# A graph-attention layer on one core: the chain from ranks to slots rebuilt, products two steps later, the second half of A-transposed stored without waiting for slots

## The chip, the cores and the metric

One Trainium2 chip, one core of it. The metric is the device time of one launch in microseconds (us). Engines are called PE (TensorE), DVE (VectorE), ACT (ScalarE), POOL (GpSimd) and SP (SyncE, which here only issues DMAs).

## The reference, cut to what matters

x is 2048x128, adj (A below) 2048x2048, W 128x128, a 1x256, all f32.

```python
h = jnp.maximum(_layernorm(x, axis=-1), 0.0)
XW = jnp.matmul(h, W)
s_col = jnp.matmul(XW, a[0, :128])
s_row = jnp.matmul(XW, a[0, 128:])
Z1 = leaky_relu(s_row[:, None] + s_col[None, :], negative_slope=0.01)
den = jnp.exp(Z1)
num = jnp.matmul(A, den)
att = jnp.where(num != 0, den / jnp.where(num != 0, num, 1.0), 0.0)
return x + jnp.matmul(A, jnp.matmul(att, XW))
```

den[k, j] depends only on s_row[k] + s_col[j], and the leaky relu has a single kink. The kernel uses that.

## The kernel before, in words

**The idea.** Nodes are sorted by their column score (ranks). Columns of den are taken in 16 blocks of 128 in sorted order. For one block, a row k of den lies wholly on one side of the kink, or, for the rows that "belong" to that block, crosses it. Rows that lie wholly on one side are summed in advance per block ("carries": 32 rows of A-transposed weighted and summed). So the product A den for one block needs only its own members' rows of A-transposed plus two carry rows. These are packed into *slots* of 126 member rows and 2 carry rows. There are S = 32 slots for each half of the columns of A-transposed (h = 0, 1, 1024 columns each), so 64 steps g.

**Stage 1, load and turn (from 0 us).** SP loads the 16 row tiles of A (1 MB each) into `ring`, four tiles deep (L230 to L235); tile r + 4 is asked for when PE has turned tile r. PE turns a tile with 16 transposes (`turn_adj`, L354), ACT copies the four PSUM banks to `big` (`copy_turned`, L582), and PE may turn a group only when ACT has copied that group of the tile before. Half 0 of A-transposed is complete when tiles 0 to 7 are copied, half 1 when all 16 are. SP stores half 0 to DRAM (`adj_t[0]`, 8 pieces of 1 MB, L242), after all loads in its queue.

**Stage 2, ranks (beside stage 1).** DVE compares each tile's scores with all later ones (L751) and its ties in its own tile (L756), through a four-deep buffer `compared`; PE counts the results after stated tiles (`COUNTS_AFTER`, `count_later`, L424), and DVE's comparison t waits for count t - 4. ACT computes the exponentials after tile 8 and exp of the broadcast row after tile 9 (L598 to L614). POOL multiplies all of `table` (XW) by the weights in one instruction (L299) and stores it (L302).

**Stage 3, from ranks to slots.** DVE finds each node's block and its place in it: L775 to L777 block bounds, PE L446, membership L789/L790, PE prefix counts in f32 (L450, L451), DVE running totals over tiles (L808 to L818), places (L821 to L825), slot numbers (L830 to L850) with comparisons against `iota_chunk`. PE computes the carries of half 0 (`carries`, 128 matmuls, L459), sorts weights and node numbers with one-hot matrices (L473; the one-hot from 16 POOL instructions, L306), and picks for every slot row the node number and two coefficients (L481: 16 pairs of f32 matmuls, from `pick_row`, DVE L854, and `pick_step`, DVE L856). Then it broadcasts the sorted weights (L490) and finishes the carries of half 1 (48 + 80 matmuls). ACT stores the carries (L621). Tiles 14 and 15 of A are turned inside this chain (L447, L452).

**Stage 4, slots and products.** For each step g: POOL gathers 128 rows of 4 KB from `adj_t[h]` by `slot_idx` into one of 8 half slots (`gather`, L314; not before slot g - 8 has been used), ACT makes the 128x128 piece of den (`den`, L631, with `slot_gp` and `slot_np` as scale and bias, DEN_LEAD = 6 steps ahead), PE multiplies (`slots`, L496, two chunks of 512 columns into one of two PSUM pairs, not before DVE has added step g - 2), DVE adds the result into `big` (`add`, L885). When a block is complete, DVE scales (L902), ACT inverts (L647, L649, L651), DVE multiplies (`att`, L910), and PE makes its product with XW (`product`, L511), LAG = 3 steps after the scaling. In half 0 a block is finished every two steps from step 16 on, in half 1 every step from 48 on:

```python
def scale_step(e):
    return 2 * e + T if e < T else S + e
def att_step(e):
    return scale_step(e) + 2
def product_step(e):
    return scale_step(e) + LAG
```

SP stores half 1 in this stage, piece k only when 2k slots are done (L247 to L251), and then reloads tiles of A-transposed into the used parts of `big` (L253), in one queue.

**Stage 5, the final products.** 128 matmuls with the reloaded A-transposed (`final`, L532), with the products left over from the loop put between them, transposes, the sum with x, and the store.

Of the kernel before, what the change touches and what calls it, by code (L numbers as in the profile page):

```python
# [21 lines left out]
P = 128  # L22
# [8 lines left out]


def build_gnn(nc, x, adj, w, a, out):
# [18 lines left out]
    COUNTS_AFTER = {7: (0, 1), 8: (2,), 9: (3, 4), 10: (5, 6), 11: (7, 8), 12: (9, 10), 13: (11, 12, 13, 14)}  # L52
    EXPS_AFTER = 8
# [5 lines left out]
    DEN_LEAD = 6  # L59
# [4 lines left out]
    LAG = 3  # L64
# [17 lines left out]
    with ExitStack() as ctx:  # L82
# [6 lines left out]
        adj_t = [nc.dram_tensor(f"adj_t{h}", (N + 2 * T, H), F32, kind="Internal").ap() for h in range(2)]  # L89
        adj_t_rows = [v[0:N, :].rearrange("(t p) i -> p t i", p=P) for v in adj_t]  # L90
# [4 lines left out]
        big = sb("big", [P, T, N])  # L95
        ring = sb("ring", [P, RING, N])
# [6 lines left out]
        half_slots = [ring[:, k // 2, k % 2 * H:(k % 2 + 1) * H] for k in range(HALF_RING)]  # L103
# [3 lines left out]
        pick_row = reg_w[:, :].rearrange("p (t r) -> p t r", r=P)  # L107
# [9 lines left out]
        def temp(*shape):  # L117
# [18 lines left out]
        iota_chunk = sb("iota_chunk", [P, T])  # L136
        node = sb("node", [P, T])
        prow = sb("prow", [P, 1])
        row_flag = sb("row_flag", [P, 4])
        a_t = sb("a_t", [P, 2])  # L140
# [13 lines left out]
        lo = sb("lo", [P, T])  # L154
        slot_idx = sb("slot_idx", [P, S], U32)
        slot_gp = sb("slot_gp", [P, S])
        slot_np = sb("slot_np", [P, S])
# [4 lines left out]
        before, after, iota_row, w_rep = [den_now[:, 4 + k, :] for k in range(4)]  # L162
# [3 lines left out]
        member = temp(T, T)  # L166
        member_flat = member.rearrange("p a b -> p (a b)")
# [4 lines left out]
        wide = temp(S, T)  # L172

        in_step = reg_sq[:, 0:T * S].rearrange("p (t s) -> p t s", s=S)
        pick_step = reg_sq[:, T * S:4 * T * S].rearrange("p (t n) -> p t n", n=3 * S)

# [3 lines left out]
        sort_in = reg_sq[:, 3 * T * S:4 * T * S].rearrange("p (t n) -> p t n", n=2 * T)  # L180
# [5 lines left out]
        TOTAL = (PAD + T) * T  # L186
        totals = [reg_sq[:, k * TOTAL:(k + 1) * TOTAL].rearrange("p (t b) -> p t b", b=T) for k in range(2)]
        tied = den_now[:, 0, :].bitcast(BF16)

        carry_sb = [half_slots[HALF_RING - 2 + h][:, 0:Q] for h in range(2)]  # L190
        sum_t = [big[:, T - 1, 0:H], ring[:, 3, 0:H]]
        att_sum = row_bc[:, :].rearrange("p (t f) -> p t f", f=P)
        x_again = ring[:, 0, :].rearrange("p (t f) -> p t f", f=P)
# [32 lines left out]
        def _(sp):  # L226
# [3 lines left out]
            for r in range(T):  # L230
                s = r % RING
                if r >= RING:

                    sp.wait_ge(adj_turned, (r - RING + 1) * C)
                sp.dma_start(ring[:, s, :], adj[r * P:(r + 1) * P, :]).then_inc(ld_adj[s], 16)  # L235

            def store_piece(h, k):
                t = k * PIECE_T
                sp.dma_start(adj_t_rows[h][:, t:t + PIECE_T, :],
                             big[:, t:t + PIECE_T, h * H:(h + 1) * H]).then_inc(adj_t_stored[h], 16)  # L240
# [12 lines left out]
            def reload(h, t):  # L253
                sp.dma_start(big[:, t, h * H:(h + 1) * H],
                             adj_t[h][t * P:(t + 1) * P, :]).then_inc(reloaded[h][t], 16)
# [21 lines left out]
        def _(pool):  # L277
# [8 lines left out]
            nc.gpsimd.affine_select(out=after, in_=ones[:], compare_op=ALU.is_gt, fill=0.0, base=0,  # L286
                                    pattern=[[-1, P]], channel_multiplier=1).then_inc(tri_ok, 1)
            for t, base, step, mult in ((iota_row, 0, 1, 0), (iota_step, 0, 1, 0), (iota_tile, 0, P, 0),
                                        (iota_chunk, R, R, 0), (iota_one, 1, 1, 0), (node, 0, P, 1), (prow, 0, 0, 1)):
# [9 lines left out]
            nc.gpsimd.tensor_tensor(table[:, :, 0:FO], table[:, :, 0:FO],  # L299
                                    w_nat[:].unsqueeze(2).broadcast_to((P, T, FO)), ALU.mult).then_inc(xw_scaled, 1)  # L300
            pool.wait_ge(xw_scaled, 1)
            pool.dma_start(xw_dram.rearrange("(t p) f -> p t f", p=P), table[:, :, 0:FO]).then_inc(xw_stored, 16)  # L302

            pool.wait_ge(lo_ok, 1)
# [9 lines left out]
            def gather(g):  # L314
# [4 lines left out]
                if g == HALF_RING - 1:  # L319

                    pool.wait_ge(carry_stored[1], 64)
                if g == S:
                    pool.wait_ge(adj_t_stored[1], 16 * PIECES)
# [4 lines left out]
            pool.wait_ge(xw_stored, 16)  # L328
            pool.wait_ge(node_sorted_ok, 1)
            pool.wait_ge(adj_turned, T * C)  # L330
            pool.wait_ge(slots_ok, 1)
            pool.wait_ge(carry_stored[0], 64)
            pool.wait_ge(adj_t_stored[0], 16 * PIECES)
            for g in range(STEPS):
                gather(g)
                if g >= HALF_RING and g % 2 == 0 and g < HALF_RING + 2 * T:
                    gather_xw((g - HALF_RING) // 2)

        @block.tensor
        def _(pe):  # L340
# [80 lines left out]
            for r in range(4, 7):  # L421
                turn_adj(r)

            def count_later(t):  # L424

                pe.wait_ge(compared_ok, t + 1)
                for b in range(t + 1, T):
# [3 lines left out]


# [5 lines left out]
            for r in range(7, T - 2):  # L438
# [5 lines left out]
            pe.wait_ge(tri_ok, 9)  # L444
            pe.wait_ge(bound_in_ok, 1)
            nc.tensor.matmul(ps[:, 1, 0:T], ones[:], bound_in, start=True, stop=True).then_inc(bound_done, 1)  # L446
            turn_adj(T - 2)  # L447

            pe.wait_ge(weights_ok, 1)
            nc.tensor.matmul(ps[:, 2, 0:T * T], before, member_flat, start=True, stop=True)  # L450
            nc.tensor.matmul(ps[:, 3, 0:T * T], ones[:], member_flat, start=True, stop=True).then_inc(prefix_done, 1)  # L451
            turn_adj(T - 1)  # L452

            def carries(h, bank, tiles):

# [516 lines left out]
```

## Time and profile before

| | us |
|---|---|
| median of 3 runs | 367.44 (365.55 to 368.42) |
| the profiled execution: its device time | 367.79 |
| its span in the trace | 366.3 |
| granted clock of PE, mean over the span | 0.981 |

The profile is of one execution. Its span runs from the first instruction to the last; 1.5 us of the device time lie outside it. Times of rows are us from the start of the span, unless marked ns. A matmul in f32 appears as two instructions (x4 is one slot or one product of two chunks). The order of work is written out by hand: each engine's program is in the order of its lines, and engines meet at semaphores only.

### The profile page before, as it was taken

How to read it: one execution, taken by the hardware profiler on the slowest of the kernel's cores; microseconds unless marked ns; L12 is line 12 of the kernel's file. 1: busy time of each engine (PE TensorE's matmuls, PEld its weight loads, DVE VectorE, ACT ScalarE, POOL GpSimd, SP SyncE). 2: the span in 40 equal slices, each digit the busy share in tenths (PEclk: the TensorE clock that was granted, in tenths of full speed). 3: DMA queues.
4: the chain of work that ended last, by engine and by line, in shares of the span. 5: the costliest groups of instructions: out<-in, count | busy, mean ns of one | idle time of the engine just before them, and what ended most of it. 6: DMA issues, size and time to landing. Idle time of an engine off the chain costs nothing.

```text
span 366.3 us, 4404 instructions
## 1 busy us (share of the span) xinstructions
PE 318.6 (87%) x1391; PEld 165.1 (45%) x1391; DVE 230.9 (63%) x344; ACT 180.1 (49%) x251; POOL 108.0 (29%) x116
## 2 busy tenths in 40 slices
PE   6999985989599767888878788788999999998995
PEld 2897875768233222333333233333433334444442
DVE  2979799865057546778686877879999981001001
ACT  1528993302232219756667575469998880010100
POOL 2000142802467745566552433434300000000000
PEclk9899997999989999999999999999999999999999
DMA  7965999991979999986777777773694831110011
GB/s 260 425 242 190 412 399 412 416 369 26 341 269 382 420 420 378 348 326 248 259 272 229 242 250 240 242 229 139 237 370 132 272 115 57 57 57 2 0 57 57
DMA packets 24986, 89.74 MB, mean 245 GB/s; under 512 B 2562, under 2 KB 4996, under 8 KB 22916
## 3 DMA queue, kind: packets, MB, share of 16 engines
q1 hardware_dynamic: 14580, 53.55, 38.6%
q0 software_dynamic: 10000, 35.66, 28.1%
q10 hardware_dynamic: 384, 0.26, 0.2%
q8 instruction: 11, 0.18, 0.2%
q14 instruction: 11, 0.09, 0.1%
HBM read 70.32 MB, written 19.14 MB: 244 GB/s over the span
## 4 chain that ended last, share of the span: by engine, by line
PE 65%; DVE 18%; issue 7%; DMA 5%; DVEq 3%; ACTq 1%; ACT 0%; SPq 0%
PE ps L508 19%; PE ps L519 16%; PE ps L539 15%; DVE big L910 6%; PE ps L350 4%; PE ps L459 3%; DMA ring<-adj_t,slot_idx 3%; DVEq L887 2%; DVE reg_w L751 2%; DVE den_now L756 2%; DMA reg_w<-in_x 2%; DVE reg_sq L751 1%; DVE big L893 1%; DVE reg_w L713 1%; PE ps L481 1%
## 5 line engine op out<-in xcount | busy, mean ns | idle before, releaser
L508 PE MATMUL ps<-ring,den_now 128*128 128x512 f32 x256 | 119.2, 604 | 11.6 <-issue 6.9
L893 DVE SCALAR_TENSOR_TENSOR big<-big,goes_on,ps 128x1024 f32 x64 | 81.8, 1278 | 56.3 <-PE ps L508 55.9
L324 POOL DMA_INDIRECT ring<-adj_t,slot_idx x64 | 67.6, 1057 | 99.3 <-PE ps L508 73.3
L508 PEld LDWEIGHTS ps<-ring,den_now 128*128 128x128 f32 x256 | 47.7, 192 | 77.6 <-issue 73.2
L519 PE MATMUL ps<-big,table 128*128 128x512 f32 x128 | 62.5, 610 | 18.7 <-DVE big L910 18.5
L539 PE MATMUL ps<-big,row_bc 128*128 128x512 f32 x128 | 56.3, 594 | 2.0 <-DVE row_bc L917 1.3
L647 ACT ACTIVATE reg_sq<-big 128x1024 f32<-128x1024 f32 x32 | 33.7, 1054 | 35.8 <-DVE big L910 23.4
L637 ACT ACTIVATE den_now<-reg_w,slot_np,slot_gp 128x128 f32 x64 | 31.0, 487 | 35.8 <-PE ps L508 24.9
L519 PEld LDWEIGHTS ps<-big,table 128*128 128x128 f32 x128 | 22.1, 189 | 58.2 <-issue 48.7
L902 DVE SCALAR_TENSOR_TENSOR reg_n<-row_bc,w_inv,big 128x1024 f32<-128x1024 f32 x32 | 41.0, 1282 | 1.5
L586 ACT COPY big<-ps 128x512 f32<-128x512 f32 x64 | 32.8, 624 | 17.2 <-PE ps L350 17.2
L910 DVE TENSOR_TENSOR big<-reg_n,reg_sq 128x1024 f32<-128x1024 f32 x32 | 39.0, 1219 | 1.0 <-ACT reg_sq L651 1.0
L539 PEld LDWEIGHTS ps<-big,row_bc 128*128 128x128 f32 x128 | 24.0, 190 | 31.7 <-issue 30.1
L649 ACT ACTIVATE reg_sq<-reg_sq,eps_col 128x1024 f32<-128x1024 f32 x32 | 36.7, 1148 | 1.0
L350 PE MATMUL ps<-ident,ring 128*128 128x128 f32 x256 | 33.0, 285 | 2.1 <-ACT big L586 2.0
L651 ACT ACTIVATE reg_sq<-reg_sq 128x1024 f32<-128x1024 f32 x32 | 33.8, 1057 | 1.0
L350 PEld LDWEIGHTS ps<-ident,ring 128*128 128x128 f32 x256 | 30.2, 148 | 3.8 <-issue 2.4
L310 POOL DMA_INDIRECT table<-xw_dram,node_sorted x16 | 22.1, 1382 | 4.9 <-issue 4.9
L949 DVE TENSOR_TENSOR ring<-ps,ring 128x512 f32<-128x512 f32 x4 | 2.8, 692 | 28.0 <-PE ps L550 28.0
L917 DVE TENSOR_TENSOR row_bc<-ps,p_nat 128x1024 f32<-128x1024 f32 x2 | 2.4, 1222 | 28.0 <-PE ps L528 28.0
L678 ACT COPY ring<-ps 128x512 f32<-128x512 f32 x4 | 2.3, 586 | 35.3 <-PE ps L539 35.3
L459 PE MATMUL ps<-big,reg_n 128*32 128x256 f32 x256 | 14.4, 380 | 0.0
(168 smaller groups left out, 199.3 us busy)
## 6 DMA issues: line engine op xcount, KB each, us to landing
ring<-in_adj SPq DMA_DIRECT2D x16, 1024.0 KB, 7.6
adj_t<-big SPq DMA_DIRECT2D x16, 1024.0 KB, 13.8
big<-adj_t SPq DMA_DIRECT2D x32, 512.0 KB, 4.7
xw_dram<-table POOLq DMA_DIRECT2D x1, 1024.0 KB, 11.8
ring<-adj_t,slot_idx POOLq DMA_INDIRECT x64, 6.1
out<-ring SPq DMA_DIRECT2D x4, 256.0 KB, 2.3
adj_t<-ring ACTq DMA_DIRECT2D x8, 32.0 KB, 4.8
table<-xw_dram,node_sorted POOLq DMA_INDIRECT x16, 10.6
```

What stands on the lines that cost most here:

```text
L324: nc.gpsimd.indirect_dma_start(out=half_slots[k], out_offset=None, in_=adj_t[h], in_offset=bass.IndirectOffsetOnAxis(ap=slot_idx[:, s:s + ...
L350: last = nc.tensor.transpose(ps[:, C + g, k * P:(k + 1) * P], ring[:, r % RING, t * P:(t + 1) * P], ident[:])
L508: nc.tensor.matmul(ps[:, b + c, :], den_now[:, k, :], half_slots[k][:, c * CH:(c + 1) * CH], start=True, stop=True).then_inc(num_done, 1)
L519: nc.tensor.matmul(ps[:, C + h * HC + c, :], table[:, J, 0:FO], big[:, J, h * H + c * CH:h * H + (c + 1) * CH], start=(J == 0), stop=(J == ...
L539: last = nc.tensor.matmul(ps[:, c, :], att_sum[:, t, :], big[:, t, c * CH:(c + 1) * CH], start=(t == 0), stop=(t == T - 1))
L586: nc.scalar.copy(big[:, g * G:(g + 1) * G, r * P:(r + 1) * P], ps[:, C + g, :].rearrange("p (k i) -> p k i", k=G)).then_inc(adj_sb, 1)
L647: nc.scalar.activation(sq, big[:, J, h * H:(h + 1) * H], ACT.Square).then_inc(squared, 1)
L649: nc.scalar.activation(sq, sq, ACT.Ln, bias=eps_col[:, 1:2]).then_inc(logged, 1)
L651: nc.scalar.activation(sq, sq, ACT.Exp, scale=-1.0).then_inc(recip_ok, 1)
L893: V.scalar_tensor_tensor(out=part, in0=part, scalar=goes_on[:, s:s + 1], in1=ps[:, b:b + HC, :].rearrange("p b n -> p (b n)"), op0=ALU.mul ...
L902: V.scalar_tensor_tensor(out=scaled[e % 2], in0=row_bc[:, h * H:(h + 1) * H], scalar=w_inv[:, J:J + 1], in1=big[:, J, h * H:(h + 1) * H], ...
L910: V.tensor_tensor(big[:, J, h * H:(h + 1) * H], scaled[e % 2], squares[e % 2], ALU.mult).then_inc(att_ok, 1)
```

## The change

In words, stage by stage:

- **Rows of A-transposed are two elements longer** (`HX = H + 2`, 4104 instead of 4096 bytes). The two extra columns hold each node's two coefficients (ACT writes them to `big`, four small instructions), so a gathered row brings its own, and ACT's `den` takes scale and bias from the gathered row. So `den(g)` now waits for gather g; DEN_LEAD goes from 6 to 3. A row of zeros is put ahead of the matrix for the empty slot rows, and the carry rows get their constants (four small DMAs on ACT's queue at the start).
- **XW is stored unscaled**, by SP after half 0; ACT scales each gathered tile (`scale_xw`). The POOL multiplication L299 is gone.
- **Ranks**: ties in the own tile are now counted with one comparison against `before`, the other comparison is 128 columns shorter, and counts start after tile 5. The exponentials move from after tile 8 to after tile 5, the row's from after 9 to after 12.
- **From ranks to slots**: the one-hot of the sort is made by ACT (16 Squares and one Relu, 128x2048) instead of POOL; membership is bf16; prefix and block totals come from bf16 matmuls (1 + 15 and 16); DVE's totals and chunk comparisons are replaced by divisions with a rounding constant; the pick is 32 bf16 matmuls of 32 columns.
- **Moved**: tile 13 is turned after the bounds, tile 14 after the broadcast of the weights, tile 15 after slot 2; the carries of half 1 after slots 5 to 12, two tiles each. POOL's first gathers wait for the ring slot they write, not for the last tile.
- **Half 1 of A-transposed is stored without waiting for slots**, and products come 5 steps after the scaling (`LAG = 5`).

The diff, cut to its core:

```diff
-    COUNTS_AFTER = {7: (0, 1), 8: (2,), 9: (3, 4), 10: (5, 6), 11: (7, 8), 12: (9, 10), 13: (11, 12, 13, 14)}
-    EXPS_AFTER = 8
+    COUNTS_AFTER = {5: (0,), 6: (1,), 7: (2,), 8: (3,), 9: (4, 5), 10: (6,), 11: (7, 8), 12: (9, 10, 11, 12, 13, 14, 15)}
+    EXPS_AFTER = 5
+    ROW_EXP_AFTER = 12
-    DEN_LEAD = 6
+    DEN_LEAD = 3
-    LAG = 3
+    LAG = 5
+    XW_LEAD = 9
+    HX = H + 2
+    H1_TURN = {2: T - 1}
+    H1_CARRIES = {5 + k: (2 * k, 2 * k + 1) for k in range(T // 2)}
+    H1_CARRIES_AT = 14
...
# SP
             sp.wait_ge(adj_sb, T // 2 * C)
+            sp.wait_ge(values_ok, 4)
             for k in range(PIECES):
                 store_piece(0, k)
+            sp.wait_ge(xw_sb, XW_BANKS)
+            sp.dma_start(xw_dram.rearrange("(t p) f -> p t f", p=P), table[:, :, 0:FO]).then_inc(xw_stored, 16)
             sp.wait_ge(adj_sb, T * C)
             for k in range(PIECES):
-                if k:
-                    sp.wait_ge(num_done, 2 * k * HC)
                 store_piece(1, k)
...
# POOL
-            nc.gpsimd.tensor_tensor(table[:, :, 0:FO], table[:, :, 0:FO],
-                                    w_nat[:].unsqueeze(2).broadcast_to((P, T, FO)), ALU.mult).then_inc(xw_scaled, 1)
-            pool.dma_start(xw_dram.rearrange("(t p) f -> p t f", p=P), table[:, :, 0:FO]).then_inc(xw_stored, 16)
-            for t in range(T):
-                nc.gpsimd.tensor_scalar(lo_hot[:, t, :], iota_row, lo[:, t:t + 1], None,
-                                        ALU.is_equal).then_inc(lo_hot_ok, 1)
+            for k, v in enumerate((w_nat, node)):
+                nc.gpsimd.tensor_tensor(sort_in[:, :, k * T:(k + 1) * T], wide[:, 0:T, :],
+                                        v[:].unsqueeze(2).broadcast_to((P, T, T)), ALU.mult).then_inc(sort_in_ok, 1)
...
                     pool.wait_ge(num_done, (g - HALF_RING + 1) * HC)
-                if g == HALF_RING - 1:
+                else:
+                    pool.wait_ge(adj_turned, (T - RING + k // 2 + 1) * C)
+                if g == S:
                     pool.wait_ge(carry_stored[1], 64)
...
# PE
+            for t in range(T):
+                last = nc.tensor.matmul(ps[:, 3, 0:T], ones_wide, member[:, t, :], start=(t == 0), stop=(t == T - 1))
+            nc.tensor.matmul(ps[:, 2, 0:T * T], before_short, member[:, :, :], start=True, stop=False,
+                             skip_group_check=True)
+            for d in range(1, T):
+                last = nc.tensor.matmul(ps[:, 2, d * T:T * T], ones_wide, member[:, 0:T - d, :],
+                                        start=False, stop=(d == T - 1), skip_group_check=True)
...
-            carries(1, 6, range(0, 6))
-            pe.wait_ge(pick_ok, 3)
+            pe.wait_ge(pick_ok, 4)
             for t in range(T):
-                last = nc.tensor.matmul(ps[:, 3, 0:3 * S], pick_row[:, t, :], pick_step[:, t, :],
+                for k, v in enumerate((pick_lo, pick_hi)):
+                    last = nc.tensor.matmul(ps[:, 3, 0:S], pick_row[:, t, :], v[:, t, :],
...
-            carries(1, 6, range(6, T))
+            turn_adj(T - 2)
...
             for g in range(STEPS):
                 slots(g)
+                if g in H1_TURN:
+                    turn_adj(H1_TURN[g])
+                if g in H1_CARRIES:
+                    pe.wait_ge(adj_sb, T * C)
+                    carries(1, 6, H1_CARRIES[g])
...
# ACT
+            for t in range(T):
+                nc.scalar.activation(lo_hot[:, t, :], iota_low, ACT.Square,
+                                     bias=minus_lo[:, t:t + 1]).then_inc(lo_square_ok, 1)
+            nc.scalar.activation(lo_hot[:, :, :], lo_hot[:, :, :], ACT.Relu, scale=-1.0,
+                                 bias=ones[:, 0:1]).then_inc(lo_hot_ok, 1)
+            copy_turned(T - 3)
             store_carries(0, 0)
...
+                act.wait_ge(gathered[k], 16 * (g // HALF_RING + 1))
                 nc.scalar.activation(den_now[:, k, :], w_bc[:, bass.ds(J * P, P)], ACT.Relu,
-                                     bias=slot_np[:, s:s + 1], scale=slot_gp[:, s:s + 1]).then_inc(den_ok, 1)
+                                     bias=half_slots[k][:, H + 1:HX], scale=half_slots[k][:, H:H + 1]).then_inc(den_ok, 1)
+            def scale_xw(J):
+                act.wait_ge(xw_gathered[J], 16)
+                nc.scalar.mul(table[:, J, 0:FO], table[:, J, 0:FO], w_sorted[:, J:J + 1]).then_inc(xw_ok, 1)
...
             for g in range(DEN_LEAD):
                 den(g)
+            copy_turned(T - 2)
             for g in range(STEPS):
                 if g + DEN_LEAD < STEPS:
                     den(g + DEN_LEAD)
+                if g in H1_TURN:
+                    copy_turned(H1_TURN[g])
+                if g == H1_CARRIES_AT:
+                    store_carries(1, 6)
+                if g == T - 1:
+                    act.wait_ge(carry_stored[1], 64)
+                if g >= XW_LEAD and (g - XW_LEAD) % 2 == 0 and g < XW_LEAD + 2 * T:
+                    scale_xw((g - XW_LEAD) // 2)
...
# DVE (the places; 27 instructions between the prefix counts and in_step become 16)
+            link(V.tensor_scalar(own_steps, ps[:, 3, 0:T], 1.0 / R, (R - 1) / (2.0 * R), ALU.mult, ALU.add))
+            link(V.tensor_scalar(own_steps, own_steps, MAGIC, None, ALU.add))
+            link(V.tensor_scalar(own_steps, own_steps, MAGIC, 1.0, ALU.subtract, ALU.max))
...
+            V.tensor_scalar(pick_lo, in_step, prow_one[:, 0:1], None, ALU.mult).then_inc(pick_ok, 1)
+            V.tensor_tensor(pick_hi, in_step, by_tile(iota_tile[:], S), ALU.mult).then_inc(pick_ok, 1)
+            for k in range(2):
+                half = slice(k * T // 2, (k + 1) * T // 2)
+                V.tensor_tensor(pick_row[:, half, :], by_tile(place[:, half], P), by_block(iota_row, T // 2),
+                                ALU.is_equal).then_inc(pick_ok, 1)
```

## Rows read from the trace of the kernel before

**Rows 1.** The page: the chain of waits, shares of the span by engine

```profile
PE 65%; DVE 18%; issue 7%; DMA 5%; DVEq 3%; ACTq 1%; ACT 0%; SPq 0%
```

**Rows 2.** Stretches: us, engines busy (instructions), granted clock, DMA share, GB/s

```profile
56.00:66.00 10.00, 5.98 (x27) 5.47 (x28) 8.44 (x34) 2.95 (x6) 4.31 (x6) 0.66 1.02 418
66.00:76.00 10.00, 10.00 (x156) 6.82 (x155) 8.98 (x28) 2.43 (x5) 6.25 (x11) 1.00 1.03 416
80.00:84.00 4.00, 2.47 (x35) 1.73 (x28) 3.96 (x8) 0.00 (x0) 0.00 (x0) 1.00 0.38 147
130.00:140.00 10.00, 6.80 (x15) 2.13 (x13) 5.38 (x5) 2.68 (x4) 4.89 (x6) 1.00 1.03 420
150.00:160.00 10.00, 7.88 (x19) 3.15 (x18) 8.36 (x8) 5.80 (x8) 6.75 (x6) 1.00 0.99 357
160.00:180.00 20.00, 16.82 (x39) 6.79 (x38) 15.07 (x13) 13.07 (x16) 12.09 (x10) 1.00 0.73 266
```

**Rows 3.** The timeline, ranks: start, length, engine, instruction, [idle before]

```profile
32.07 7.94 ACT L586 COPY big<-ps 128x512 f32<-128x512 f32 x16
39.40 1.81 DVE L751 TENSOR_SCALAR_CACHE_REDUCE reg_w<-reg_n,c_nat 128x1536 bf16<-128x1536 f32 x1 [2.57 <-PE ps L428]
44.57 3.62 POOL L299 TENSOR_TENSOR table<-table,w_nat 128x2048 f32<-128x2048 f32 x1
44.75 3.58 DVE L756 SCALAR_TENSOR_TENSOR den_now<-reg_n,c_nat,den_now 128x128 bf16<-128x128 f32 x1
51.31 10.44 SPq L239 DMA_DIRECT2D adj_t<-big  x7
57.65 0.34 DVE L756 SCALAR_TENSOR_TENSOR den_now<-reg_n,c_nat,den_now 128x128 bf16<-128x128 f32 x1
```

**Rows 4.** The chain that ended last, from ranks to slots: start, length, what

```profile
0.86 6.18 DMA reg_w<-in_x
...
67.78 7.04 PE ps L459 x128
74.83 3.70 PE ps L473 x32
78.62 2.29 DVE reg_w L854
80.91 1.82 DVE reg_sq L856 x3
82.78 3.81 PE ps L481 x32
86.59 3.60 PE ps L490 x32
90.19 4.50 PE ps L459 x80
...
98.55 10.70 PE ps L508 x20
...
134.60 1.96 PE ps L508 x4
```

**Rows 5.** The same chain in half 0 (repeats every 6.46 us, 16 products)

```profile
231.82 1.73 PE ps L508 x4
...
234.96 1.23 DVE big L910
236.32 1.96 PE ps L519 x4
```

**Rows 6.** The same chain in half 1, and the first final product

```profile
293.15 1.72 PE ps L508 x4
...
297.50 7.11 PE ps L539 x16
```

**Rows 7.** The page: a group of instructions, and a DMA issue with its median us to landing

```profile
L637 ACT ACTIVATE den_now<-reg_w,slot_np,slot_gp 128x128 f32 x64 | 31.0, 487 | 35.8 <-PE ps L508 24.9
...
ring<-adj_t,slot_idx POOLq DMA_INDIRECT x64, 6.1
```

More of the change, by code:

```diff
@@ L161, in build_gnn @@
         den_now = sb("den_now", [P, HALF_RING, P])
[L162 removed]
+        iota_low, iota_row, before, w_rep = [den_now[:, 4 + k, :] for k in range(4)]
         bound_in = temp(T)
         member_ext = temp(T, T + 1)
[L166 to L167 removed]
+        member = temp(T, T // 2).rearrange("p a b -> p (a b)").bitcast(BF16).rearrange("p (a b) -> p a b", b=T)
         carry_w = temp(T, 2 * T)
@@ L285, in _ @@
                                     pattern=[[1, P]], channel_multiplier=-1).then_inc(tri_ok, 1)
[L286 to L289, printed above, removed]
+            for t, base, step, mult in ((iota_row, 0, 1, 0), (iota_low, -P, 1, 0), (iota_step, 0, 1, 0),
+                                        (iota_tile, 0, P, 0), (iota_one, 1, 1, 0), (node, 0, P, 1), (prow, 0, 0, 1),
+                                        (prow_one, 1, 0, 1)):
                 nc.gpsimd.iota(t[:, :], pattern=[[step, t.shape[1]]], base=base, channel_multiplier=mult,
@@ L437, in _ @@
             nc.tensor.matmul(ps[:, 1, 0:1], ones[0:1, :], top[:], start=True, stop=True).then_inc(top_spread, 1)
-            for r in range(7, T - 2):
+            for r in range(5, T - 3):
                 turn_adj(r)
@@ L590, in _ @@
             nc.scalar.activation(std, mean_var[:, :, 1], ACT.Sqrt, bias=eps_col[:, 0:1]).then_inc(std_ok, 1)
-            for r in range(4):
+            for r in range(3):
                 copy_turned(r)
+            act.wait_ge(wa_done, 1)
+            act.wait_ge(tri_ok, 9)
+            nc.scalar.copy(before_short, before).then_inc(shorts_ok, 1)
+            nc.scalar.copy(ones_wide, ones[:]).then_inc(shorts_ok, 1)
+            copy_turned(3)
             for c in range(C):
@@ L595, in _, with exponentials @@
                 nc.scalar.copy(row_bc[:, c * CH:(c + 1) * CH], ps[:, (c + 2) % C, :]).then_inc(row_sb, 1)
-            for r in range(4, T):
+            def exponentials():
+                act.wait_ge(top_spread, 1)
+                nc.scalar.mul(shift[:, 0:1], ps[:, 1, 0:1], STEEP).then_inc(shift_ok, 1)
+                nc.scalar.mul(shift[:, 1:2], ps[:, 1, 0:1], -STEEP).then_inc(shift_ok, 1)
+                act.wait_ge(nat_ok, 2)
+                act.wait_ge(shift_ok, 2)
+                nc.scalar.preload_act_table_set("natural_log_exp_and_others")
+                nc.scalar.activation(w_nat[:], c_nat[:], ACT.Exp, scale=STEEP, bias=shift[:, 0:1]).then_inc(exps_ok, 1)
+                nc.scalar.activation(p_nat[:], s_nat[:], ACT.Exp, scale=SLOPE).then_inc(exps_ok, 1)
+                nc.scalar.activation(gp_nat[:], s_nat[:], ACT.Exp, bias=shift[:, 1:2]).then_inc(exps_ok, 1)
+                act.wait_ge(exps_ok, 3)
+                for h in range(2):
+                    nc.scalar.copy(big[:, :, h * HX + H], gp_nat[:]).then_inc(values_ok, 1)
+                    nc.scalar.mul(big[:, :, h * HX + H + 1], p_nat[:], -1.0).then_inc(values_ok, 1)
@@ L597, in _, with row_exponentials @@
+            def row_exponentials():
+                act.wait_ge(row_sb, C)
+                nc.scalar.activation(row_bc[:], row_bc[:], ACT.Exp, scale=STEEP,
+                                     bias=shift[:, 1:2]).then_inc(row_exp_ok, 1)
+            for r in range(4, T - 3):
                 copy_turned(r)
                 if r == EXPS_AFTER:
-                    act.wait_ge(top_spread, 1)
-                    nc.scalar.mul(shift[:, 0:1], ps[:, 1, 0:1], STEEP).then_inc(shift_ok, 1)
-                    nc.scalar.mul(shift[:, 1:2], ps[:, 1, 0:1], -STEEP).then_inc(shift_ok, 1)
@@ L828, in _ @@
[L828 to L834 removed]
+            dve.wait_ge(member_ok, 1)
```

276 lines of the change are left out of this document (123 added, 153 removed).

## The prediction, made before the change had run

> **What bounds the kernel now.** I read the page's chain first, then the same chain in order of time, then busy times and DMA by stretches, then the timeline where a term needed it. PE carries 65% of the chain and DVE 18% [rows 1], but the reason changes by stage.
>
> *Ranks, 27 to 58 us.* DVE compares without a pause but for two holes: 2.57 us waiting for PE's counts at 39.40, and one 128-column instruction that takes 3.58 us instead of the 0.34 of its like, exactly while POOL multiplies `table` for 3.62 us [rows 3]. Beside it ACT copies turned tiles at 7.94 / 4 = 2.0 us a tile [rows 3], and PE may not turn faster.
>
> *Ranks to slots, 58 to 98.55.* From 67.78 on it is one line: carries 7.04, sort 3.70, DVE's pick matrices 2.29 + 1.82, pick 3.81, broadcast 3.60, carries of half 1 4.50, then den, and slot 0 at 98.55 [rows 4]. DMA is full to about 80 + 0.38 x 4 = 81.5 us and then falls off [rows 2].
>
> *Slots 0 to 16.* Slot 16 starts at 134.60, 36.05 us after slot 0 [rows 4]: 2.25 us a slot, where PE alone needs 1.73. In 130 to 140 DMA moves 420 GB/s at a share of 1.03 [rows 2]: DMA bound.
>
> *Half 0, 16 products.* Each pair of slots and its product take 6.46 us. The att multiplication (1.23) starts only after PE has finished the first slot of the pair and DVE has added it; the product waits for att, and PE stands [rows 5]: 3 x 1.73 = 5.19 us of PE work in 6.46. DMA's share is 0.73 [rows 2].
>
> *Half 1.* The period is 3.72, set by DVE's add, scale and att; PE needs 3.44. *End.* From slot 63 at 293.15 to the span's end at 366.3 there are 73.15 us, PE bound, the first final product at 297.50 [rows 6].
>
> **Part 1: ranks.** Taking away POOL's instruction gives 3.24 us (3.58 - 0.34). Counting from tile 5 would take away the 2.57. The shorter comparisons give some 2 us. But the order of ACT becomes the next wait. Tile 4 is copied from 32.07 as before; the exponentials then come after tile 5, with the four writes into `big` an estimated 3.3 us (2.2 before, plus four small ones); so tile 6 is copied at 39.4 and tiles 7 to 12 every 2.0 us, tile 12 ending at 53.7. DVE's comparison t needs count t - 4, which follows tile t + 1 for t up to 8, so DVE runs at ACT's pace and its last comparison ends at about 53.8. Before it was 58.0 (57.65 + 0.34) [rows 3]. I take 4.2 us; 0 to 8 are the ends.
>
> **Part 2: ranks to slots.** After 53.8: bounds 2.4 us, tile 13 and the bf16 counts some 6 (PE's clock stood at 0.66 in this stretch before [rows 2], and it has the same pauses now, so I count these at half rate), then carries, 62 to 69, and sort, to 73. DVE's places (16 instructions for 27) and pick matrices end at 68.7, beside the carries: 2.29 + 1.82 leave the path. The pick goes from 3.81 to an estimated 2 (bf16, 32 columns; 0.5 to 3.8 are its bounds). Slot numbers are there at 75. That the broadcast (3.60) and tile 14 follow puts them beside the gathers, and the 2.8 + 4.50 of half 1's carries go into the slots. The 16 Squares and the Relu on ACT (an estimated 5 us, from 57) lie ahead of tile 13's copy and end at 62, before the sort asks for them.
>
> **Part 3: what is late next.** Gathers need half 0 stored. The stores were issued from 51.31 [rows 3], DMA was full to 81.5, and now 1.05 MB of XW stand behind them, not before: 2.5 us at 416 GB/s. So the stores end at 79.0, and 4 us of part 2's gain are worth nothing. First gather at 79.4; landing 6.1, den 0.49 [rows 7]: slot 0 at 86.0, 12.5 us earlier. Ends: 82 (landing 3, stores earlier) and 91 (part 2 late).
>
> **Part 4: slots 0 to 21.** PE: 21 x 1.73 + 1.75 (tile 15) + 7.04 (carries of half 1) = 45.1. DMA: half 1's stores start at about 93 with all eight pieces queued. If the two queues share 420 GB/s equally, a gather of 0.525 MB takes 2.5 us: 8 early ones at 1.3 and 13 at 2.5 = 43. Before, 2.25 each would be 47.3. New is ACT's wait at step 15 for the carries' store, ahead of the first inversion and all later dens; den is only 3 steps ahead now (behind the wait: dens 19 on, for which PE's slots wait, and DVE's att 0, for which its adds wait). It lands in 4 to 8 us; I add 3.7. Slot 21 at 86.0 + 51 = 137; ends 131 and 143. Tiles 14 and 15 cost ACT 2.0 each, under the gathers' latency.
>
> **Part 5: half 0 with LAG 5.** The product now follows att by three steps, so that wait is gone: 13 pairs remain from slot 21 to slot 47. What is late next? Per pair (20 us of [rows 2] are 3.10 pairs): PE 5.19; DVE 15.07 / 3.10 = 4.87, plus some 0.3 until it sees slot and PE sees its add; ACT 13.07 / 3.10 = 4.2 + up to 0.49 for `scale_xw` = 4.7; POOL 3.9 and its issue. DMA: two gathers, a reload and an XW tile are 1.64 MB: 4.5 us by 266 / 0.73 = 364 GB/s, 4.6 by the 357 of 150 to 160. All lie within 15% of 5.2, half 1's stores still have some 2 MB to go at the start, and den sits behind the gather. I take 5.5 (5.2 to 6.46 are the ends): 71.5. Slot 47 at 208.5, where it was 231.82 + 1.73 = 233.55 [rows 5].
>
> **Part 6: half 1 and the end.** Slot 47 to 63 took 293.15 - 233.55 = 59.6. It stays DVE bound, only the first steps are shorter: 57 (56 to 59.6). LAG gives here nothing and takes something back: five products instead of three are left over behind slot 63, 2 x 1.72 = 3.4, and the last of them has no final product behind it to cover ACT's copy of the sums: 1.0. Tail 73.15 + 4.4 = 77.6.
>
> Sum: 208.5 + 57 + 77.6 = 343.1 of span, + 1.5 outside = 344.6, on the profiled execution's 367.79. The median of the runs lies 0.35 lower: 344.3, rounded **344.5 us**.
>
> **A rule weighed.** The trace has no row of 4104 bytes; the 4096-byte ones move at 420 GB/s at full share [rows 2]. The Trainium skill, "DMA: Bandwidth & Descriptors", section "How a descriptor splits into AXI transactions", says that a piece which does not start on a multiple of 256 bytes reads from the boundary below and spends beats of 32 bytes on bytes that it drops. With a pitch of 4104 nearly every row starts off the boundary; by that page an estimated 132 beats for 128, 3%, and 17 or 18 transactions for 16. By the rule the 55 us in which DMA is full would be 2 to 5 us longer, and A would end at 347 to 349, inside its own range; no run here shows it. My sum holds no such term.
>
> **Rivals.**
>
> *A, as forecast.* 344.5.
>
> *B, stores ahead of gathers.* Eight pieces queue at once. For: DMA was already full beside paced stores. If they are served first, gathers stand for most of 8.4 MB / 420 = 20 us, in which 8 filled slots cover some 14; with dens behind gathers, slot 21 comes 6 to 8 late: 352. Against: later the queue is then empty, so part comes back.
>
> *C, all covers hold.* Slot 21 at 132, period 5.2: 132 + 67.6 + 57 + 77.6 + 1.1 = 335.5. For: no engine alone needs more than 5.2. Against: four are near it.
>
> *D, LAG brings nothing.* Another wait (dens behind gathers, att behind ACT, now with `scale_xw`) holds the period at 6.46: 344.5 + 13 x 0.96 = 357. For: ACT had its waits at att too. Against: it has over 1.5 us free in each pair.
>
> *E, slower: the long rows are cut.* If a row of 4104 bytes moves as 4096 and a piece of 8, each costs one more piece. The load of x is 2048 pieces of 512 bytes in 6.18 us [rows 4], at most 48 ns for one on each of 16 queues. Gathers 8192 and stores 4096 rows make 768 a queue: up to 37 us in a stage that DMA then bounds; six of them delay the first gather. About 30 exposed: 374. It decides from some 31 ns a piece on (24 us, the whole gain). Against: adj's rows of 8 KB move as one.
>
> Chances: A 0.52, B 0.15, C 0.13, D 0.10, E 0.08, something else 0.02. The likeliest one's own range is 338 to 350. For 8 in 10 I take 335 to 357, with part of C and D cut. 1% is about what a measurement of this kernel can tell from no change. Faster by more than that: A to D, less a mishap, 0.88. Slower: most of E, 0.07. Same: 0.05.
>
> **What would show it.** Last comparison near 53.8; no 3.58 us instruction; slot numbers by 76 but the first gather not before 78, waiting for the store; slot 0 at 86; slot 21 near 137 with DMA full; products in half 0 every 5.5 us with no wait of the product (L519) for att (L910), PE over 90% busy there; period 3.72 in half 1; a tail of 77 to 78 us behind slot 63. Wrong I would be if ACT, not the store, held the first slots; if the gathers took over 8 us to land under the stores; or if DMA moved under 300 GB/s at full share.

## The result: slower, 390.4 us for 366.8, and the profile after

| | us |
|---|---|
| before, median of 4 | 366.81 (365.55 to 368.42) |
| changed, median of 4 | 390.43 (388.4 to 391.3) |
| ratio | 1.0633, 95% interval 1.0572 to 1.0695 |
| spans of the profiled executions | 366.3 and 388.8 |
| forecast | 344.5, range 335 to 357 |

The forecast was wrong in sign. An execution over 1.5% above the fastest of its kernel counts as slow, and the medians below leave such ones out, so that runs 3 and 10 stand at 367.3 and 350.5 us where the recorded expectations have 367.7 and 350.9. Where the 22.5 us of span came from is seen best in the starts of DVE's additions (one a slot), which the timeline lists one by one:

| us | add 0 | add 16 | add 21 | add 47 | add 63 | span |
|---|---|---|---|---|---|---|
| before | 101.1 | 136.8 | 153.4 | 237.3 | 296.1 | 366.3 |
| changed | 107.8 | 166.6 | 186.8 | 255.8 | 312.9 | 388.8 |
| stage, changed less before | +6.7 | +23.1 | +3.6 | -14.9 | -1.7 | +5.7 |

The page of the changed kernel: its chain by engine and by line (shares of the span, against [rows 1]), two DMA queues (packets, MB, share of 16 engines' span) and the store of half 0 among the DMA issues. DMA now stands in the chain with 21%, and DVE has fallen from 18% to 3%. The gathers, `ring<-adj_t`, have gone from 3% to 9% of the chain, and `adj_t<-big`, a store, is new in it with 9%.

```profile
PE 60%; DMA 21%; issue 5%; ACT 4%; DVE 3%; SPq 3%; POOL 2%; ACTq 1%; DVEq 0%; POOLq 0%
PE ps L517 22%; PE ps L548 15%; PE ps L528 13%; DMA ring<-adj_t,slot_idx 9%; DMA adj_t<-big 9%; PE ps L355 5%; SPq L249 2%; ACT big L607 2%; POOL ring L328 2%; DMA adj_t<-reg_sq 1%; DVE big L925 1%; DMA den_now<-in_L_gnn_a 1%; PE ps L400 1%; PE ps L409 1%; PE ps L417 1%
...
q1 hardware_dynamic: 16644, 54.63, 44.6%
q0 software_dynamic: 9728, 34.67, 26.7%
...
adj_t<-big SPq DMA_DIRECT2D x16, 1026.0 KB, 26.4
```

Busy time by stretches of the changed kernel; the columns are those of [rows 2]:

```profile
66.00:76.00 10.00, 9.82 (x152) 7.27 (x142) 8.26 (x21) 2.82 (x7) 0.00 (x0) 0.96 1.08 241
...
86.00:96.00 10.00, 0.00 (x0) 0.00 (x0) 0.00 (x0) 0.00 (x0) 0.00 (x0) 0.50 1.11 223
...
136.00:146.00 10.00, 7.01 (x50) 2.56 (x43) 3.48 (x3) 1.48 (x3) 4.42 (x5) 1.00 1.05 308
...
216.00:236.00 20.00, 20.00 (x47) 8.13 (x45) 18.35 (x16) 15.99 (x23) 8.25 (x8) 1.00 0.89 301
```

Look at the last two columns. In 66 to 76 DMA was fully busy before and after, but it moved 416 GB/s then [rows 2] and 241 now. From 86 to 96 no engine has an instruction: all wait for the rest of half 0's stores, which move at 223 GB/s, with nothing beside them but XW's store in pieces of 512 bytes; the 241 of 66 to 76 is the rate of half 0's stores alone. In 136 to 146, with half 1 being stored, it is 308 against 420. In half 0's steady stage the rate is no matter: PE is busy 20.00 of 20, as forecast.

The timeline says what waited, and on what:

```profile
55.84 0.35 DVE L812 SCALAR_TENSOR_TENSOR reg_sq<-reg_n,c_nat,den_now 128x128 bf16<-128x128 f32 x1
...
75.97 0.19 DVE L911 TENSOR_TENSOR slot_idx<-block_of,ps 128x32 uint32<-128x32 f32 x1 [1.29 <-PE ps L488]
...
97.63 1.19 POOL L328 DMA_INDIRECT ring<-adj_t,slot_idx  x1 [36.29 <-DMA adj_t<-big]
```

The last comparison ends at 56.2 (58.0 before [rows 3]; forecast 53.8). The slot numbers are there at 76.2, as forecast (75). But POOL then waits for the store of half 0 until 96.8, where I had put 79.0. The chain in order of time, over the slots, half 0 and half 1 (against [rows 4 to 6]):

```profile
61.27 35.38 DMA adj_t<-big
...
132.79 26.68 DMA ring<-adj_t,slot_idx
...
168.94 5.66 DMA adj_t<-reg_sq
...
234.33 3.67 PE ps L517 x8
238.00 1.72 PE ps L528 x4
239.72 3.46 PE ps L517 x8
...
306.94 1.96 PE ps L517 x4
308.90 1.72 PE ps L528 x4
310.62 3.71 issue
314.33 8.74 PE ps L548 x16
```

A gather stands in the chain for 26.68 us, the carries' store (step 15) for 5.66. Half 0's pair takes 5.3 us (239.72 - 234.33 = 5.39, the mean (255.8 - 186.8) / 13 = 5.31) and PE never stands in it. Behind slot 63 PE stands 3.71 us, and the first final product takes 8.74 us where it took 7.11 [rows 6].

### The profile page after: what moved, and what is told of

It is laid out like the page before. It is cut to its first block, busy times and chain, and to the rows that moved or that the text cites. A ratio compares the mean times of both kernels' runs of the same rounds, so it can differ in the third digit from the quotient of the medians.

```text
span 388.8 us, 4565 instructions
## 1 busy us (share of the span) xinstructions
PE 326.0 (84%) x1435; PEld 168.4 (43%) x1435; DVE 219.1 (56%) x328; ACT 191.2 (49%) x291; POOL 88.8 (23%) x100
## 3 DMA queue, kind: packets, MB, share of 16 engines
q1 hardware_dynamic: 16644, 54.63, 44.6%
## 4 chain that ended last, share of the span: by engine, by line
PE 60%; DMA 21%; issue 5%; ACT 4%; DVE 3%; SPq 3%; POOL 2%; ACTq 1%; DVEq 0%; POOLq 0%
PE ps L517 22%; PE ps L548 15%; PE ps L528 13%; DMA ring<-adj_t,slot_idx 9%; DMA adj_t<-big 9%; PE ps L355 5%; SPq L249 2%; ACT big L607 2%; POOL ring L328 2%; DMA adj_t<-reg_sq 1%; DVE big L925 1%; DMA den_now<-in_L_gnn_a 1%; PE ps L400 1%; PE ps L409 1%; PE ps L417 1%
## 5 line engine op out<-in xcount | busy, mean ns | idle before, releaser
L517 PE MATMUL ps<-ring,den_now 128*128 128x512 f32 x256 | 127.8, 630 | 46.2 <-ACT den_now L683 42.1
L328 POOL DMA_INDIRECT ring<-adj_t,slot_idx x64 | 64.5, 1008 | 128.4 <-PE ps L517 78.2
L683 ACT ACTIVATE den_now<-reg_w,ring 128x128 f32 x64 | 30.9, 487 | 74.1 <-DMA ring<-adj_t,slot_idx 59.8
L548 PE MATMUL ps<-big,row_bc 128*128 128x512 f32 x128 | 57.9, 607 | 5.0 <-issue 3.7
L528 PE MATMUL ps<-big,table 128*128 128x512 f32 x128 | 60.0, 592 | 0.0
L607 ACT COPY big<-ps 128x512 f32<-128x512 f32 x64 | 33.3, 598 | 11.1 <-PE ps L355 10.7
L528 PEld LDWEIGHTS ps<-big,table 128*128 128x128 f32 x128 | 24.2, 189 | 30.8 <-issue 30.8
L355 PE MATMUL ps<-ident,ring 128*128 128x128 f32 x256 | 35.5, 297 | 1.5 <-ACT big L607 1.5
L355 PEld LDWEIGHTS ps<-ident,ring 128*128 128x128 f32 x256 | 32.5, 156 | 3.2 <-issue 3.1
L313 POOL DMA_INDIRECT table<-xw_dram,node_sorted x16 | 20.2, 1261 | 4.9 <-issue 4.9
L468 PE MATMUL ps<-big,reg_n 128*32 128x256 f32 x256 | 16.6, 388 | 0.2 <-issue 0.2
```

The costliest lines, as they stand in the source:

```text
L328: nc.gpsimd.indirect_dma_start(out=half_slots[k], out_offset=None, in_=adj_t[h], in_offset=bass.IndirectOffsetOnAxis(ap=slot_idx[:, s:s + ...
L355: last = nc.tensor.transpose(ps[:, C + g, k * P:(k + 1) * P], ring[:, r % RING, t * P:(t + 1) * P], ident[:])
L517: nc.tensor.matmul(ps[:, b + c, :], den_now[:, k, :], half_slots[k][:, c * CH:(c + 1) * CH], start=True, stop=True).then_inc(num_done, 1)
L528: nc.tensor.matmul(ps[:, C + h * HC + c, :], table[:, J, 0:FO], half_of(h, J, c * CH, CH), start=(J == 0), stop=(J == T - 1), skip_group_c ...
L548: last = nc.tensor.matmul(ps[:, c, :], att_sum[:, t, :], half_of(c // HC, t, c % HC * CH, CH), start=(t == 0), stop=(t == T - 1))
L607: nc.scalar.copy(big[:, g * G:(g + 1) * G, first:first + P], ps[:, C + g, :].rearrange("p (k i) -> p k i", k=G)).then_inc(adj_sb, 1)
```

## The experiments

Times are medians; the kernel before ran beside each group and lay at 366.6 to 367.0. Fifteen kernels ran. The edits are given against the kernel that the name begins with.

**1. Only the pitch, in the kernel before.** Rows of A-transposed in DRAM start every 4104 bytes; what is moved is still 4096.

```diff
-        adj_t = [nc.dram_tensor(f"adj_t{h}", (N + 2 * T, H), F32, kind="Internal").ap() for h in range(2)]
+        adj_t = [nc.dram_tensor(f"adj_t{h}", (N + 2 * T, H + 2), F32, kind="Internal").ap() for h in range(2)]
```

> The kernel before, only the DRAM tensors of A-transposed have a row pitch of 4104 bytes; every row moved is still 4096 bytes (the 8 bytes between are filled with zeros once, near 26 us; the row index is multiplied by the pitch). Theory 1 (rows that start off a boundary are what halves the stores): half 0's stores land near 97 us and not at 81.5, full-share DMA in 60:80 falls from 416 to about 250 GB/s, and with half 1's stores slow too the time is 385 to 395 us. Theory 2 (the longer rows of 4104 bytes, or a row tail of 8 bytes, are the cause, not their start): 367 to 370 us and 416 GB/s as before.

**2. Its control,** the same with `H + 128`, a pitch of 4608.

> The control for the run with 4104: the same edits at a pitch of 4608 bytes, so that every row starts on a multiple of 512. Theory 1 expects 366 to 369 us, 416 GB/s in 60:80. If the way of indexing or the filling of the padding costs anything, it shows here: 370 us or more. Theory 3 (the power-of-two pitch of 4096 itself helps or hurts) would show as a change of the full-share rate either way.

Measured: 405.4 and 411.4 us at 4104, above both expectations, and 367.25 at 4608, a ratio of 1.0017 (0.9992 to 1.0043) to before. The time at 4104 must not be read as the price of the pitch: the filling of the 8-byte gaps, 4160 tiny pieces, cost a good part of it. It is seen in the page's GB/s (40 slices of 10.25 us) as the fall to 53 to 69:

```profile
GB/s 266 407 156 68 53 69 292 355 374 233 241 244 265 391 319 313 311 273 319 345 271 229 294 226 244 251 247 243 177 171 387 130 239 99 51 59 45 0 27 76
```

What can be read is the rate while half 0 is stored, far behind the filling (slices 10 to 13), and in the stretch

```profile
100.00:120.00 20.00, 18.46 (x232) 14.95 (x228) 11.59 (x29) 2.71 (x5) 0.00 (x0) 1.00 1.06 234
```

against the same rows of 4096 bytes at a pitch of 4608:

```profile
60.00:80.00 20.00, 17.04 (x189) 13.45 (x189) 15.92 (x56) 4.77 (x9) 10.57 (x16) 0.83 1.02 416
```

234 GB/s against 416 at the same full share, with not one byte more per row: where the rows lie does it, not their length. The way of indexing and a filling with long pieces cost nothing that the total shows.

**3. The changed kernel with a pitch of 4608** (`(ROWS, HX)` to `(ROWS, H + 128)`; rows of 4104 bytes are still moved).

> The changed kernel, only its DRAM rows have a pitch of 4608 bytes instead of 4104 (filled once; still 4104 bytes are moved per row). Theory 1: stores of half 0 end near 80 us, the first gather is issued near 80 instead of 97.6, the DMA-bound slots get faster, and the time comes to 342 to 352 us, the forecast's. Theory 2 (length of the row): 385 us or more, half 0 landing near 97. Between the two if both start and tail cost.

Measured: 367.3 us, 23.1 less than the changed kernel, level with before (1.0031, 0.9998 to 1.0064) and between its two expectations.

```profile
60.00:80.00 20.00, 18.91 (x256) 15.66 (x257) 16.55 (x53) 9.69 (x24) 1.38 (x2) 0.84 1.02 399
```

In 60 to 80 DMA moves 399 GB/s where the changed kernel moved 247, and the first gather goes out at 85.9. So the pitch is the cause of the whole loss. It does not explain the forecast's missing gain of 22: the first gather came 6.5 us later than forecast (2 MB of padding, some 5 us at 410 GB/s, is moved here and nowhere in the forecast), and add 21 stands at 163.4 where 139 was forecast.

**4. The changed kernel with half 1's stores paced again,** at 4104 (`if k: sp.wait_ge(num_done, 2 * k * HC)` back).

> The changed kernel with half 1's stores paced again by the slots (piece k after 2k slots), the pitch left at 4104. Theory 4 (the eight unpaced pieces starve the gathers; most of the loss is there): slots 5 to 16 no longer wait 3 to 4 us each, 365 to 375 us. Theory 1: the stores take the same DMA time whenever they run, the first gather stays at 97.6 and the time moves by under 6 us: 384 to 391.

**5. Both together.**

> Rows at a pitch of 4608 bytes and half 1's stores paced by the slots again. With the pitch the changed kernel takes 367.7 us; its slots 6 to 16 come 2.9 us apart with DMA full. Theory 4 (unpaced stores starve the gathers): slot 21 at least 6 us earlier, 355 to 362 us. Theory 5 (the gathers and dens are late because the chain of tile 15, den and gather is long, whatever the stores do): 366 to 370 us, or a little slower, as pacing cost 10 us at the pitch of 4104.

Measured: 401.2 us, 10.7 more than without pacing, outside both expectations; and 364.5 at 4608, 2.8 less, between its two expectations. My reading, which these two runs fit but do not show: at the low rate half 1's store is itself what bounds slots 5 to 20, and pacing only delays it; at the full rate pacing leaves the gathers room. Unpaced stores are not what made the change slow.

**6. LAG back at 3** in the changed kernel at 4608 (`LAG = 5` to `LAG = 3`).

> The changed kernel with a pitch of 4608 bytes, and LAG back at 3. The step of the forecast on LAG: 13 to 16 products of half 0 at 6.46 us each instead of 5.27, so 15 to 19 us lost, against 4.4 (as forecast) to 9 us (as the idle time of 3.7 and the low clock behind slot 63 suggest) won back at the end: 374 to 381 us. If LAG brought nothing: 359 to 364.

Measured: 381.5 us, 14.2 more than with 5, a little over the 374 to 381 expected. Between additions 21 and 47 it takes 83.9 us for 69.0.

**7. LAG alone in the kernel before:** 5 in half 0 and 3 in half 1; and **8.** 5 in both.

```diff
-    LAG = 3
+    LAG = 5
-        return scale_step(e) + LAG
+        return scale_step(e) + (LAG if e < T else 3)
```

> The kernel before, with the products of half 0 five steps after the scaling and those of half 1 still three. If the wait of the product for att was what held half 0's period, it goes from 6.46 to 5.2 to 5.5 us and nothing is paid at the end: 349 to 355 us. If another wait takes its place (den, POOL, DMA at a share near 0.9): 362 to 367.

> The kernel before with LAG 5 in both halves; beside 348.25 us with 5 and 3 it prices the two later products of half 1 alone. The forecast's term: 4.4 us, 352.7. With the idle time behind slot 63 that the changed kernel shows (3.7 us, and some 1.9 at the low clock): 357 to 358.

Measured: 348.25 us (0.9483, 0.9464 to 0.9502), just under the 349 to 355 expected, and 355.04, between the 352.7 and the 357 that were put on it. So one constant in half 0 is worth 18.7 us (14.9 of them between additions 21 and 47, 83.9 us for 69.0), and half 1's part of it costs 6.8. The chain of the first of them in half 0, against [rows 5]: no DVE, no wait, slots and products back to back.

```profile
193.89 3.45 PE ps L508 x8
197.34 1.72 PE ps L519 x4
199.05 1.72 PE ps L508 x4
...
200.78 1.95 PE ps L508 x4
202.73 1.72 PE ps L519 x4
204.45 3.45 PE ps L508 x8
```

(two pairs from 193.89 to 204.45: 5.28 each). The first final product waits for DVE's last addition. With 5 and 3 PE stands 0.64 us for it, with 5 in both 3.72, and the final product takes 9.79 us for 7.11. First 5 and 3, then 5 in both:

```profile
278.37 0.64 issue
279.02 7.11 PE ps L539 x16
```

```profile
272.44 1.72 PE ps L519 x4
274.15 3.72 issue
277.87 9.79 PE ps L539 x16
```

**9. Tile 15 ahead of slot 0** in the changed kernel at 4608: `H1_TURN = {}`, `turn_adj(T - 1)` and `copy_turned(T - 1)` right behind tile 14's (so that both copies also stand ahead of the first dens).

> The changed kernel with a pitch of 4608 bytes; tile 15 is turned and copied right after tile 14, ahead of slot 0, where PE and ACT stand idle. Theory 5 (tile 15 behind slot 2 holds gathers 6 and 7, 8.6 us of waiting in POOL, and then den 6 and slot 6): slot 6 comes 8 to 12 us earlier and the time is 356 to 362 us. Theory 4 (the stores, which then start earlier too): the gain is eaten, 365 to 369.

Measured: 361.1 us, 6.2 less. In the run at 4608 with tile 15 behind slot 2, POOL held gather 6 for 8.6 us, and den 6 then stood 9.0 (timeline):

```profile
101.92 0.93 POOL L334 DMA_INDIRECT ring<-adj_t,slot_idx  x1 [8.62 <-PE ps L362]
...
111.45 0.49 ACT L696 ACTIVATE den_now<-reg_w,ring 128x128 f32 x1 [9.01 <-issue]
```

**10. The changed kernel with rows of 4096 bytes.** The coefficients are picked with the node number, each as two bf16 parts, in the same 32 matmuls (96 columns); den does not wait for the gather. `HX = H`, `DEN_LEAD = 6`, and

```diff
+            for k, v in enumerate((gp_nat, p_nat)):
+                link(V.tensor_copy(parts[:, 2 * k, :], v[:]))
+                link(V.tensor_tensor(parts[:, 2 * k + 1, :], v[:], parts[:, 2 * k, :], ALU.subtract))
...
+                    V.tensor_tensor(pick_sets[j][:, :, (k + 1) * S:(k + 2) * S], in_step, by_tile(parts[:, 2 * k + j, :], S),
+                                    ALU.mult).then_inc(pick_ok, 1)
...
-                act.wait_ge(gathered[k], 16 * (g // HALF_RING + 1))
-                                     bias=half_slots[k][:, H + 1:HX], scale=half_slots[k][:, H:H + 1]).then_inc(den_ok, 1)
+                                     bias=slot_np[:, s:s + 1], scale=slot_gp[:, s:s + 1]).then_inc(den_ok, 1)
```

> The changed kernel with rows of 4096 bytes at a pitch of 4096 again: the two coefficients do not travel in the rows, each is split into two bf16 parts and picked with the node number (96 columns instead of 32 in the same 32 bf16 matmuls), den takes them from slot_gp and slot_np and no longer waits for the gather, DEN_LEAD is 6. No padding has to be filled. Theory 1 (the rows' start is the one mis-sized term): half 0's stores end near 79 us, first gather near 80, and what is left over the forecast of 344.5 is the wait on tile 15 and the tail behind slot 63 (some 8 and 5 us): 355 to 362 us. If den behind the gather was a cost of its own: 350 to 355.

Measured: 350.5 us (0.9548, 0.9507 to 0.9589). The first gather goes out at 80.36, which is the forecast's 79.4 within 1 us.

**11. The same, with den 3 ahead and behind its gather again.**

> The changed kernel with rows of 4096 bytes (350.92 us), with den again only 3 steps ahead and waiting for its gather, as the changed kernel has it. Theory 6 (den behind the gather costs by itself): 354 to 362 us, the share of the 16.8 us between the run at 4608 and the run with rows of 4096 that is neither the filling nor the row's length. Theory 7 (PE waits for the same gather anyway): 350 to 352.

Measured: 363.5 us, 13.0 more, more than the 3 to 11 that theory 6 had: addition 0 comes 3.2 us later, additions 0 to 21 take 68.1 us for 60.1, and behind that nothing differs. The edit holds the wait and the shorter lead together, and no run divides them. It is a wait that I had seen and priced at next to nothing. The waits of the two kernels say how it works (line, waited for: us in total, times, longest). First with the den that waits, then without:

```profile
PEld ps L519 <- ACT den_now L678: 20.3, 15, 5.0
...
PE ps L519 <- ACT den_now L678: 15.2, 5, 4.5
...
ACT den_now L678 <- DMA ring<-adj_t,slot_idx: 7.5, 4, 4.6
```

```profile
PE ps L519 <- DMA ring<-adj_t,slot_idx: 5.2, 2, 4.2
...
PEld ps L519 <- ACT den_now L677: 3.8, 7, 1.0
```

ACT does its work in order. When den g + 3 stands for its gather, what is behind it on ACT stands too (tile 15's copies, the carries' store, the inversions), and a gather's lateness reaches PE through ACT instead of being met at the slot itself.

**12 and 13. The best parts together:** rows of 4096, tile 15 ahead of slot 0, LAG 5 and 3; unpaced, then paced.

> As the run with rows of 4096 bytes, with tile 15 turned ahead of slot 0 (6.6 us in the run at 4608) and LAG 5 in half 0 but 3 in half 1 (theory: 4.4 to 9 us). 338 to 348 us, below the kernel before with the same LAG (348.25), if the shortened chain is worth anything by itself; 348 or more if the stage of the slots is bound by DMA alone, whatever starts it.

> The same with half 1's stores paced by the slots. Theory 4 (unpaced stores starve the gathers): 3 to 8 us faster than without pacing. Theory 5: within 2 us of it.

Measured: 342.0 us (0.9335, 0.9295 to 0.9376) and **340.0 us** (0.9292, 0.9248 to 0.9335), the lowest median of the study: 26.6 us under before and 50 under the change as it was made. The 2.0 between the two lie within their intervals, so what pacing gives here is not clear of noise. Against the kernel before with the better LAG (348.25), the shortened chain and what came with it are worth 8.3.

**14 and 15. Which boundary?** The kernel before at 4160 (65 x 64) and 4352 (17 x 256); one execution each.

> The kernel before at a pitch of 4160 bytes (65 x 64), rows moved of 4096. Only the rate counts, the total holds the filling of 64-byte pieces. If a start on a multiple of 64 bytes is enough: over 400 GB/s while half 0 is stored and nothing else moves, as at 4096 and 4608. If a multiple of 512 (or 256) is needed: 230 to 300 GB/s, as at 4104.

> The same at 4352 bytes (17 x 256). If a start on a multiple of 256 is enough: over 400 GB/s for half 0's stores; if 512 is needed, half the rows start off it and the rate lies between, 300 to 380.

The stretch 60 to 80, half 0's stores, at 4160 and then at 4352:

```profile
60.00:80.00 20.00, 19.25 (x222) 14.87 (x226) 16.21 (x46) 4.77 (x9) 10.58 (x16) 0.87 1.03 406
```

```profile
60.00:80.00 20.00, 18.34 (x202) 14.71 (x206) 14.86 (x47) 4.77 (x9) 10.58 (x16) 0.83 1.02 417
```

Measured: 366.4 and 368.3 us, level with before. A start on a multiple of 64 bytes is enough for nearly the whole rate (406 for 416). On multiples of 8 alone it is lost. Between 8 and 64 nothing was tried. Nor does a run divide two readings of the loss: at 4104 rows start off a multiple of 64, and neighbouring rows also meet within one stretch of 64 bytes; at 4160, 4352 and 4608 neither holds. Rows at a pitch of 4608 that start 8 bytes in would tell.

## Why the prediction was wrong, point by point

**Part 1, ranks: the mechanism was right, the size was not.** 1.8 us gained (58.0 to 56.2) for 4.2. The instruction of 3.58 us is gone, but DVE now waits 5.5 us in all for PE's counts behind ACT's copies (five waits), where it waited 2.6 once; tile 12 was copied at 55.2 for 53.7.

**Part 2, ranks to slots: right as a sum.** Slot numbers at 76.2 for 75. Within it the one-hot on ACT ended at 66.3 for 62, and the pick took 1.0 us for 2.

**Part 3, "the stores end at 79.0": this step failed and turned the sign.** "2.5 us at 416 GB/s" took the rate of rows of 4096 bytes for rows that start every 4104. The stores moved 215 to 247 GB/s and ended at 96.8; the prediction's own sign of being wrong, under 300 GB/s at full share, came true. I had named the edit and weighed it: the Trainium skill's page "DMA: Bandwidth & Descriptors", section "How a descriptor splits into AXI transactions", is where my estimate of 3% came from. At 4160 the trace agrees with that size (406 for 416 GB/s, 2.4%); at 4104 the measurement is 40 to 45% less and decides. That rule is about reads beyond what is wanted; reading such rows was indeed cheap: 301 GB/s at a share of 0.89 in 216 to 236, of a mix of gathers and reloads, beside 321 at 0.92 with rows of 4096 (run 10, 160 to 180). It is the writing of them that is slow. Rival E had the right place and the right side, at 374 still 16 us short, with a wrong mechanism: rows are not cut, they are moved as single packets of 4104 bytes. Queue q1 has 16644 packets for 14580; the 2064 more are the 2048 of XW's store, which moved there.

**Part 4, slots 0 to 21: failed twice.** 79.0 us from add 0 to add 21 (186.8 - 107.8) for 51. First, "share 420 GB/s equally" is the same mis-sized rate: half 1's stores run at 308 GB/s in sum with the gathers, and the gather in the chain takes 26.68 us. Second, with the rate mended (run 3) it is still 67.6. There "I add 3.7" for den and the carries was far too little: den behind its gather costs 13.0 (run 11; 8.0 in this stretch, 3.2 ahead of it), tile 15 behind slot 2 another 6.2 (run 9). "Tiles 14 and 15 cost ACT 2.0 each, under the gathers' latency" overlooked that gathers 6 and 7 wait for tile 15. Run 12 takes 55.5 for this stretch, run 13 54.4: the 51 was a little short even so.

**Part 5, half 0: right.** 5.31 us a pair for 5.5, 69.0 for 71.5, with PE busy all the time. Rival D (LAG brings nothing) is refuted by runs 6 and 7.

**Part 6: half 1 right (57.1 for 57), the end a term mis-sized.** 6.8 us (run 8 less run 7) for 4.4. The two products are there (3.4), and the copy behind the last of them takes 0.4 more, not 1.0. The term left out is PE's clock. With LAG 5 in half 1 PE is through with slot 63 and its product while DVE still has an att, a scaling and its last addition to do, idles 3.7 us, and starts again at a lower clock (granted 0.56 in 278 to 284 of run 8, for 1.00 in 279 to 286 of run 7; 0.76 in 313 to 320 of the changed kernel). The first final product takes 9.79 us in run 8 for 7.11 in run 7. In sum that is the 6.5 us by which the two traces differ behind the start of DVE's last addition (76.7 for 70.2). The idle time itself costs nothing, as that addition comes no later: 57.2 us behind addition 47 in both runs.

**The missing gain, settled:** 390.4, less 23.1 (pitch), 13.0 (den behind its gather) and 3.8 that no run divides (the padding's filling and the longer rows, which go together in run 3), makes 350.5; less 8.6 (tile 15 early and half 1's LAG, run 12) and 2.0 (run 13, not clear of noise) makes 340.0. Rival B is a small part at most: pacing gives 2.8 us in run 5, costs 10.7 at the pitch of 4104, and gives 2.0 or nothing in run 13. The range of 335 to 357 held what the change would take with its rows whole, not what it took.

## What to carry to other kernels

When a row in DRAM grows by a few bytes, ask first where the *next* row starts, and measure the store's rate by a stretch of the trace in which nothing else moves, before anything is built on it: here 8 bytes a row, with the wait for the gather that they bring, turned a gain of 16 us (run 10) into a loss of 24. A wait put on an engine that works in order is paid by everything behind it, so let the consumer that needs both operands do the waiting. And a distance between stages (LAG) is worth setting for each stage by what bounds it: 5 where DVE's result came just too late, 3 where the products left over lengthen the end.

## What the hardware showed that I had not expected

Stores of rows of 4 KB from SBUF to DRAM, at a full DMA share: 416 or 417 GB/s with the rows at a pitch of 4096, 4352 or 4608 bytes, 406 at 4160, 234 at 4104; with rows of 4104 bytes themselves, 399 at a pitch of 4608 and 241 at 4104. The loss is not a fixed price on each row, though seven rows of eight start off a multiple of 64 there. Of the 578 rows that the changed kernel's trace has between 66 and 76 us, 290 took 175 ns or less, and 235 took over 240, up to 1434; at the pitch of 4608 (run 3, 60 to 80) 1710 of 1770 took 175 ns or less. What holds the others up is open. Filling 8-byte gaps at a pitch of 4104 (4160 pieces) held the whole core's DMA at 53 to 69 GB/s for some 30 us. And a stall of PE is paid for twice. In run 3 it idled 4.02 us before slot 6 (the stall of ACT shown under run 9), and the granted clock then stood at 0.50 from 112 to 116, the lower of its two levels (1.2 GHz for 2.4): the slot's four matmuls take 3.78 us where 1.95 is usual.

```profile
111.99 3.78 PE L524 MATMUL ps<-ring,den_now 128*128 128x512 f32 x4 [4.02 <-ACT den_now L696]
```
